# Attention and ternary FFN on eight cores: the order of the first part of the program, the place of the weight sums, and the end of the FFN bursts

**Profile.** The page is one execution under the profiler, slowest core; times in us unless marked ns, Lnnn a source line. Parts: engine busy times, 40 slices in busy tenths (PEclk is TensorE's granted clock), DMA queues, the critical chain, the costliest instruction groups (busy, mean ns, idle before and its releaser), DMA issues.

```text
span 1769.4 us, 36635 instructions; the slowest of 8 cores (1747.9 to 1769.4 us)
## 1 busy us (share of the span) xinstructions
PE 1565.8 (88%) x13404; PEld 605.4 (34%) x13404; DVE 801.4 (45%) x1032; ACT 1354.3 (77%) x1568; POOL 233.4 (13%) x342
## 2 busy tenths in 40 slices
PE   3876789996677789799999999999999999999988
PEld 1333344542122224233334333334333334333333
DVE  4416778873887848723222332323323223232333
ACT  2435568844699896799996899986999976999920
POOL 1110111121002000211110011110111110121111
PEclk9987899998799999899999899999999999999989
DMA  9953555489658413511110111110111210421037
GB/s 178 235 195 114 172 165 193 155 226 294 223 160 250 165 43 120 161 54 61 55 61 25 31 54 56 61 55 1 55 58 52 61 55 14 119 78 67 26 113 250
DMA packets 57236, 199.57 MB, mean 113 GB/s; under 512 B 8164, under 2 KB 14308, under 8 KB 55272
## 3 DMA queue, kind: packets, MB, share of 16 engines
q1 hardware_dynamic: 28360, 111.24, 20.7%
q0 software_dynamic: 28704, 86.00, 16.5%
HBM read 152.12 MB, written 45.09 MB: 111 GB/s over the span
## 4 chain that ended last, share of the span: by engine, by line
ACT 41%; PE 28%; issue 11%; DMA 8%; DVE 8%; SPq 1%; ACTq 1%; DVEq 0%; POOL 0%; POOLq 0%
ACT PTW L794 39%; PE pw L1344 12%; PE pw L1208 4%; PE pw L1184 3%; DMA twb<-wupT 2%; PE pw L1196 2%; DMA hb<-wdnT 2%; DMA q_sc<-kst 2%; PE pt L1166 2%; DVE asum L920 1%; PE pw L1381 1%; PE pw L1279 1%; DVE stat L865 1%; PE pw L1258 1%; DVE cacc L907 1%
## 5 line engine op out<-in xcount | busy, mean ns | idle before, releaser
L794 ACT ACTIVATE PTW<-pw 128x1024 bf16<-128x1024 f32 x1024 | 978.5, 1022 | 59.5 <-PE pw L1260 54.3
L1258 PE MATMUL pw<-qT,ktg 64*128 64x512 bf16 x1024 | 393.6, 388 | 56.5 <-ACT PTW L794 54.3
L1260 PE MATMUL pw<-qT,ktg 64*128 64x512 bf16 x1024 | 396.5, 390 | 0.0
L1279 PE MATMUL pw<-PTW,vg 128*32 128x512 bf16 x4096 | 321.6, 391 | 7.7 <-DVE rd L1039 7.7
L1344 PE MATMUL pw<-xf,wup 128*128 128x512 bf16 x1024 | 222.3, 379 | 2.1 <-ACT hT L802 2.1
L1258 PEld LDWEIGHTS pw<-qT,ktg 64*128 64x128 bf16 x1024 | 94.3, 93 | 371.5 <-issue 339.5
L1362 PE MATMUL pw<-wdn_b,hT 64*128 64x512 bf16 x1600 | 220.0, 376 | 0.0
L1288 PE MATMUL pw<-PTW,ones_bf 128*32 128x512 bf16 x2048 | 202.9, 386 | 0.0
L619 POOL DMA_DIRECT2D recs<-rd x128 | 64.8, 512 | 640.1 <-DVE rd L1041 638.3
L1344 PEld LDWEIGHTS pw<-xf,wup 128*128 128x128 fp8e4 x1024 | 99.6, 98 | 124.6 <-issue 5.6
L802 ACT ACTIVATE hT<-pw 128x512 bf16<-128x512 f32 x128 | 76.0, 597 | 84.7 <-PE pw L1344 84.7
(11 more groups left out here) (131 smaller groups left out, 1554.5 us busy)
## 6 DMA issues: line engine op xcount, KB each, us to landing
xbuf<-x_rot SPq DMA_DIRECT2D x14, 2048.0 KB, 11.1
twb<-wdnT SPq DMA_DIRECT2D x28, 512.0 KB, 3.9
twb<-wupT SPq DMA_DIRECT2D x27, 512.0 KB, 8.7
hb<-wupT SPq DMA_DIRECT2D x24, 512.0 KB, 5.1
kt_sc<-kst POOLq DMA_DIRECT2D x16, 512.0 KB, 9.0
vp_sc<-vst POOLq DMA_DIRECT2D x16, 512.0 KB, 6.8
hb<-wdnT SPq DMA_DIRECT2D x16, 512.0 KB, 18.8
recs<-rd POOLq DMA_DIRECT2D x128, 64.0 KB, 1.9
```

Of the source, the lines that this page charges most:

```text
L794: s.activation(PTW[n % NPT][:, :], pW[n % 2][:, :], AF.Exp, bias=0.0, scale=SCALE).then_inc(a_e, 1)
L1258: t.matmul(pW[n % 2][:, 0:QTS], ktg[0:64, kc * 128:(kc + 1) * 128], qT[g % 2][0:64, col:col + QTS], start=True, stop=True)
L1260: t.matmul(pW[n % 2][:, 512:512 + QTS], ktg[64:128, kc * 128:(kc + 1) * 128], qT[g % 2][64:128, col:col + QTS], start=True, stop=True).the ...
L1279: ins = t.matmul(pNum[quad * 32:quad * 32 + 32, 0:QTS], vg[:, kc * 128 + quad * 32:kc * 128 + quad * 32 + 32], PTW[n % NPT][:, hd * 512:hd ...
```

**Starting point.**

- time, median of 3 runs: 1766.85 us (1766.23 to 1767.26)
- the profiled execution: its own time: 1771.14 us
- its span, slowest core (core 5): 1769.4 us
- spans of the cores: 1747.9 to 1769.4 us
- busy share PE / ACT / DVE / POOL: 88% / 77% / 45% / 13%
- mean granted TensorE clock, die 0 / die 1: 0.962 / 0.959
- ACT exponentials (PTW<-pw), 1024 of them: 978.5 us busy, 1022 ns each by the page

**Task.**

```python
# x (2, 8192, 1024); 16 heads of 64; REDUCTION 2; d_ff 4096; all float32
xn = layernorm(x)
q  = xn @ q_w.T + q_b
xd = depthwise_conv1d(xn over rows, 3 taps, stride 2, padding 1) + conv_b
k, v = xd @ k_w.T + k_b, xd @ v_w.T + v_b               # 4096 rows
att = softmax(q k^T / 8) v ; attn = att @ out_w.T + out_b
def ternary_linear(x, w):
    alpha = mean(|w|);  w_t = sign(w) * (|w| > 0.5 * alpha)
    return (x / rms(x)) @ w_t.T
ffn = ternary_linear(gelu(ternary_linear(xn, w_up)), w_down)
return x + attn + ffn
```

**Modification.**

- The front has a regular order: the queries of all four own units, then keys and values of groups 0 to 7. Before, keys and values of group 0 stood between the queries.
- The four halo rows (the row before each quarter) are loaded, normalised and transposed behind the first unit instead of ahead of it; the first transpose waits for the identity matrix alone.
- The query weights come in three pieces (256, 256 and 512 columns) instead of two halves; the key and value weights are loaded behind units 2 and 3 of x. The stores of the queries move from GpSimd's queue to SyncE's and get semaphores of their own.
- VectorE's 32 weight sums of the front begin in group 1 (two in each of groups 1 to 4) instead of group 5; SyncE loads their tiles between the units of x. The first threshold's product is not set before step 7.
- In a burst ScalarE leaves the last two of 16 squares to VectorE, which also folds the sum of squares from 1024 to 512 columns; TensorE sums it with 4 products instead of 16, at step UPC+3 instead of UPC+1, and ScalarE reads it at UPC+4. The down products begin at steps 115, 217, 317 and 417 instead of 116, 216, 316 and 416.

```diff
-FRONT = ([("Q", 0), ("Q", 1), ("K", 0), ("Q", 2), ("V", 0), ("Q", 3)]
-         + [(k, n) for n in range(1, NGR) for k in ("K", "V")])
+FRONT = [("Q", u) for u in range(4)] + [(k, n) for n in range(NGR) for k in ("K", "V")]
...
-DNC = ((116, 212), (216, 312), (316, 412), (416, 513))
-FRONT_SUMS = {("K", 5): {7: 1}, ("V", 5): {3: 1, 4: 1, 5: 1, 6: 1, 7: 1}, ("K", 6): {1: 1, 3: 1, 5: 1, 6: 1, 7: 1},
-              ("V", 6): {g: 1 for g in range(1, 8)}, ("K", 7): {g: 1 for g in range(1, 8)},
-              ("V", 7): {g: 1 for g in range(7)}}
+DNC = ((115, 212), (217, 312), (317, 412), (417, 513))
+FRONT_SUMS = {("V", 5): {3: 1, 4: 1, 5: 1, 6: 1, 7: 1}, ("K", 6): {6: 2, 7: 1},
+              ("V", 6): {g: 1 for g in range(2, 8)}, ("K", 7): {1: 1, 3: 1, 4: 1, 6: 1, 7: 1},
+              ("V", 7): {1: 1, 3: 1, 4: 1, 6: 1, 7: 1}}
+for _n in range(1, 5):
+    FRONT_SUMS["V", _n] = {6: 1, 7: 1}
...
+ACT_SQUARES = 14
...
             if v == 40:
+                c = max(c, 6)
                 ev["thr0"] = c
...
     def sp_program(e):
-        for vec, t in ((x_halo, xh), (ident_in, ident_sb[:, :])):
-            e.dma_start(out=t, in_=vec[:, :]).then_inc(d_small, 16)
+        e.dma_start(out=ident_sb[:, :], in_=ident_in[:, :]).then_inc(d_id, 16)
         for a in range(NB):
...
+        e.wait_ge(a_hn, 1)
+        e.wait_ge(d_qw[2], 16)
+        load_unit(2)
+        e.wait_ge(a_norm, NB)
+        load_unit(3)
+        for u in range(2):
+            for h in range(2):
+                store_queries(u, h)
+        e.wait_ge(a_norm, 2 * NB)
+        e.wait_ge(d_x[0], 16)
+        load_unit(4)
...
-        e.wait_ge(*q_free)
-        for v in range(len(VL)):
+        ahead = {6: (0, 1, 2), 10: (3, 4), 12: (5, 6), 14: (7, 8)}
+        for u in range(6, NU):
+            e.wait_ge(a_norm, NB * (u - 2))
+            load_unit(u)
+            if u == 6:
+                e.wait_ge(*q_free)
+            for v in ahead.get(u, ()):
+                load_visit(v)
+        for v in range(9, len(VL)):
...
     def pool_program(e):
-        e.wait_ge(d_xa[0][1], 16)
-        out, in_ = half_cols(qwT, qwT_in, 0)
-        e.dma_start(out=out, in_=in_).then_inc(d_qw[0], 16)
-        e.wait_ge(d_xa[1][1], 16)
-        out, in_ = half_cols(qwT, qwT_in, 1)
-        e.dma_start(out=out, in_=in_).then_inc(d_qw[1], 16)
-        e.wait_ge(d_xa[1][NB - 1], 16)
-        e.dma_start(out=bass.AP(kwT, 0, [[G * D, 128], [D, G], [1, D]]),
-                    in_=kwT_in[:, :].rearrange("(g p) c -> p g c", p=128)).then_inc(d_kw, 16)
+        for i, (s, lo, hi) in enumerate(((d_xa[0][1], 0, 256), (d_xa[0][NB - 1], 256, 512), (d_xa[1][1], 512, D))):
+            e.wait_ge(s, 16)
+            out, in_ = q_cols(lo, hi)
+            e.dma_start(out=out, in_=in_).then_inc(d_qw[i], 16)
...
                 for fc in range(FG):
                     gelu(u, fc)
-                    if fc % 2 == 1 and fc >= 3:
+                    if fc % 2 == 1 and fc >= 3 and fc // 2 - 1 < ACT_SQUARES:
                         square(u, fc // 2 - 1)
-                square(u, FG // 2 - 1)
...
+            v.wait_ge(v_acc, 15 * u + k - 1)
+            if k < ACT_SQUARES:
+                v.wait_ge(a_sq, ACT_SQUARES * u + k + 1)
             else:
-                v.wait_ge(a_sq, 16 * u + k + 1)
-                v.wait_ge(v_acc, 15 * u + k - 1)
-                v.tensor_add(hacc[:, :], hacc[:, :], squares_buf(u, k)[:, :]).then_inc(v_acc, 1)
+                v.wait_ge(a_g, FG * u + 2 * k + 2)
+                pair = hT[:, 2 * k * QTS:(2 * k + 2) * QTS]
+                v.tensor_tensor(squares_buf(u, k)[:, :], pair, pair, ALU.mult).then_inc(v_sq, 1)
+                v.wait_ge(v_sq, 2 * u + k - ACT_SQUARES + 1)
+            v.tensor_add(hacc[:, :], hacc[:, :], squares_buf(u, k)[:, :]).then_inc(v_acc, 1)
+            if k == FG // 2 - 1:
+                v.wait_ge(v_acc, 15 * (u + 1))
+                v.tensor_add(hacc[:, 0:512], hacc[:, 0:512], hacc[:, 512:1024]).then_inc(v_fold, 1)
...
-            t.wait_ge(v_acc, 15 * (u + 1))
+            t.wait_ge(v_fold, u + 1)
             take_aux(c)
             for j in range(QSUB):
-                for h in range(2):
-                    ins = t.matmul(aux[:, j:j + 1], hacc[:, h * 512 + j * 128:h * 512 + j * 128 + 128],
-                                   ones_sq[:, 0:1], start=(h == 0), stop=(h == 1))
+                ins = t.matmul(aux[:, j:j + 1], hacc[:, j * 128:(j + 1) * 128],
+                               ones_sq[:, 0:1], start=True, stop=True)
...
-        for u in range(2):
-            for a in range(NB):
-                turn(u, a)
-            for og in range(G):
-                query(u, og)
-        for og in range(G):
-            keys(0, og)
+        for a in range(NB):
+            turn(0, a)
+        for og in range(G):
+            query(0, og)
+            if og == 0:
+                turn_halo()
+            if og >= 4:
+                turn(1, og - 4)
+        for og in range(G):
+            query(1, og)
         for a in range(NB):
             turn(2, a)
         for og in range(G):
             query(2, og)
-        for i in range(G):
-            value_rows(0, i)
-        for a in range(NB):
-            turn(3, a)
+            if og >= 6:
+                turn(3, 2 * og - 12)
+                turn(3, 2 * og - 11)
         for og in range(G):
             query(3, og)
-        for n in range(1, NGR):
+        for n in range(NGR):
             for og in range(G):
                 keys(n, og)
-                if n == 1:
-                    turn(4 + og // 4, og % 4)
...
-                if c == UPC[u] + 1:
+                if c == UPC[u] + 3:
                     square_sums(u, c)
```

More of the change, by code:

```diff
@@ L328, in build_nc @@
     d_xa = [sems(f"d_xa{u}_", NB) for u in range(2)]
-    d_qw, d_kw, d_vw = sems("d_qw", 2), sem("d_kw"), sem("d_vw")
+    d_qw, d_kw, d_vw, d_id = sems("d_qw", 3), sem("d_kw"), sem("d_vw"), sem("d_id")
     d_small, d_x = sem("d_small"), sems("d_x", 3)
@@ L357, in build_nc @@
     d_at, d_af = sem("d_at"), sem("d_af")
+    v_fold, v_sq = sem("v_fold"), sem("v_sq")
     p_up, a_g, a_sq, v_acc, p_ss, a_l2, a_e2, v_rms, v_r2 = (
@@ L361, in build_nc @@
     d_yt, d_y = sems("d_yt", 4), sems("d_y", 4)
-    SMALL = 7 * 16
+    SMALL = 6 * 16
     def n_slot(n, slot, of=2):
@@ L370, in build_nc, with kst_done @@
     x_stored = [(d_xo[0], 32), (d_xo[1], 32)]
-    kv_stored = ([(d_kst[i], 16 * n_slot(NKST, i, 3)) for i in range(3)]
+    def kst_done(k):
+        if k < 8:
+            return d_qst[k % 3], 16 * (k // 3 + 1)
+        return d_kst[k % 3], 16 * (k // 3 + 1 - n_slot(8, k % 3, 3))
+    kv_stored = ([kst_done(NKST - 1 - i) for i in range(3)]
                  + [(d_vst[i], 16 * n_slot(2 * NGR, i, 3)) for i in range(3)])
@@ L383, in sub_rows, with q_cols @@
         return t[u * UR:(u + 1) * UR, :].rearrange("(p a) c -> p a c", a=NB)[:, a, :]
-    def half_cols(t, src, h):
-        return (bass.AP(t, h * 512, [[G * D, 128], [D, G], [1, 512]]),
-                src[:, h * 512:(h + 1) * 512].rearrange("(g p) c -> p g c", p=128))
+    def q_cols(lo, hi):
+        return (bass.AP(qwT, lo, [[G * D, 128], [D, G], [1, hi - lo]]),
+                qwT_in[:, lo:hi].rearrange("(g p) c -> p g c", p=128))
     aux = pF[0]
@@ L401, in sp_program @@
                         in_=x_rot[0:UR, :].rearrange("(p a) c -> p a c", a=NB)[:, a, :]).then_inc(d_xa[0][a], 16)
-        for vec, t in ((q_b, qb_sb), (k_b, kb_sb), (v_b, vb_sb), (conv_b, cb_sb), (conv_w, cw_sb)):
-            e.dma_start(out=t[:, :], in_=vec[:, :]).then_inc(d_small, 16)
+        for vec, t in ((x_halo, xh), (q_b, qb_sb[:, :]), (k_b, kb_sb[:, :]), (v_b, vb_sb[:, :]),
+                       (conv_b, cb_sb[:, :]), (conv_w, cw_sb[:, :])):
+            e.dma_start(out=t, in_=vec[:, :]).then_inc(d_small, 16)
         e.wait_ge(d_xa[0][NB - 1], 16)
@@ L408, in sp_program, with load_unit @@
                         ).then_inc(d_xa[1][a], 16)
[L409 to L418, removed]
+        def load_unit(u):
             e.dma_start(out=xbuf[u % 3][:, :],
@@ L421, in sp_program, with store_queries @@
                         ).then_inc(d_x[u % 3], 16)
+        def store_queries(u, h):
+            k = KST["Q", u] + h
+            e.wait_ge(a_acc, FIRST["Q", u] + 4 * h + 4)
+            e.dma_start(out=q_sc[h * 512:(h + 1) * 512, u * UR:(u + 1) * UR].rearrange("(g p) c -> p g c", p=128),
+                        in_=kst[k % 3][:, :]).then_inc(d_qst[k % 3], 16)
+        e.wait_ge(a_hn, 1)
[9 more added lines that the diff above has]
+        load_unit(4)
+        for h in range(2):
+            store_queries(2, h)
+        e.wait_ge(a_norm, 3 * NB)
+        load_unit(5)
+        for h in range(2):
+            store_queries(3, h)
         def load_visit(v):
@@ L526, in kst_landed @@
             for h in range(2):
-                k = KST[kn] + h
-                e.wait_ge(d_kst[k % 3], 16 * (k // 3 + 1))
+                e.wait_ge(*kst_done(KST[kn] + h))
```

(122 more changed lines are left out.)

6 lines of the change are left out of this document (3 added, 3 removed).

**Outcome.** The kernel now needs 3.5% less time.

The changed kernel takes 1701.68 us (median of 4 runs, 1695.95 to 1719.38) against 1766.54 us of the kernel before measured beside it; the ratio is 0.9648, with a 95% interval of 0.9594 to 0.9702. That is 3.5% faster. The profiled execution took 1701.41 us, with a span of 1699.9 us on its slowest core (core 0); before it was core 5 with 1769.4 us. In the experiments the ratios leave out runs in which one die was disturbed, and the medians do not, so ratios are given there.

A forecast was written before the change was run, and what follows sets the result against it. TensorE was taken as bound by work's arrival in the first 230 us, later by waits for weight sums and sums of squares. Gains of 46 + 10 + 18 = 74 us gave 1693 us, between 1672 and 1722.

The forecast's parts named there:

- The front: First 230 us: even groups of 32 to 35 us put the keys of group 2 near 184 us, 46 us earlier.
- The first threshold: TensorE's threshold product waits 18.7 us for VectorE's weight sums; earlier sums give back about 10 us.
- The start of the queries: Start of the front: taking the halo off, 7.6 us of wait, starts the queries about 6 us earlier, at 26.
- dense transfers: Query phases: they end near 115 us with some waiting for x, as DMA share is 0.82 at 243 GB/s, bytes unchanged.
- The strongest way to the other side: Front: late key and value weights start group 0 keys near 170 us, gain lost, about 1771 us; chance of slower 0.02.
- The burst ends: Four attention burst ends: shorter waits, fewer square products, two squares off ScalarE; 4.5 us each, 18 in all.
- most of the 3.5 us of products that sum the squares: At each burst end on TensorE: most of the 3.5 us of square products vanish, with the wait of 4 us.

**Why the prediction was right, and where it was not.**

**The main cause of the 65 us.** The kernel became faster, 1766.5 to 1701.7 us, mainly because the new order of work on VectorE, ScalarE and TensorE keeps TensorE busy in the first 230 us: four query phases, then keys and values of one group after the other. The first exponential of the attention came 55.1 us earlier. With the new order but the old transfers (query stores, key and value weights) it came 49.0 us earlier than before, and the time was 0.9641 of before. With the old order and only the query stores and the value weights moved it came 7.6 us earlier, and the time was 0.9982 of before, no measurable difference. The two gains add up to within 2 us of the 55.1. The kernel with the new order also kept three smaller parts of the change: the halo rows behind the first unit, the query weights in three pieces, and the early weight sums. No run separates the first two from the regular order. The start of the queries, 7.3 us earlier (25.1 instead of 32.4 us), most likely belongs to them rather than to the order of the groups: TensorE waited 7.6 us for the halo before, and that wait is gone. The early sums are no part of the gain ahead of the first exponential: with them put back it came 2.5 us earlier still.

**How the old order lost the time.** Before, TensorE was idle for 26.8 of the 76 us from 155 to 231 us, and the largest part of the chain of waits there ran through VectorE and ScalarE. In the keys and values of groups 0 and 1 of the changed kernel (107.4 to 172.3 us) it is idle for 2.5 us. The timeline of PE of the kernel before has there

```profile
164.33 0.38 PE L1196 MATMUL pw<-xdT,kwT_sb 128*128 128x512 bf16 x1 [2.63 <-DVE xdT L912]
167.34 0.59 PE L1196 MATMUL pw<-xdT,kwT_sb 128*128 128x512 bf16 x1 [2.63 <-DVE xdT L912]
...
209.64 1.01 PE L1166 MATMUL pt<-ident_sb,nbuf 128*128 128x128 bf16 x8 [8.54 <-ACT nbuf L698]
210.44 3.15 PE L1208 MATMUL pw<-vwT_sb,xdT 128*128 128x512 bf16 x8
216.36 1.01 PE L1166 MATMUL pt<-ident_sb,nbuf 128*128 128x128 bf16 x8 [2.77 <-ACT nbuf L698]
```

Two of the first key products waited 2.63 us each for a convolution (xdT), and each of the last rows' transposes, with the value products behind it, waited 8.54 or 2.77 us for a normalised row (nbuf): these are the two kinds of stall of this stretch, 5.3 and 20.2 us in all. By the program's order, other steps of VectorE and ScalarE stood between. Eight value products take 3.15 us behind such a wait at 210.44 us, and 1.89 us in the changed kernel. The granted clock is 0.84 of full from 155 to 231 us before and 1.00 in the keys and values of groups 0 and 1 after; so before a part of the time is at the lower of the two levels of 1.2 and 2.4 GHz, after waits of 2.8 to 8.5 us. Not each wait did it: the key product behind the first 2.63 us, at 164.33, still took 0.38 us. Between the first query product and the keys of group 2 the gaps shrank by 37 us and the clock gave back 14 us of TensorE's busy time (146.5 to 132.5 us). The Trainium skill, page "TensorE: Matmul & The Clock Gate", section "HAM oscillation — how this bites in real kernels", describes a kernel in which the waits between groups of matmuls throttle the array, so that the next group starts at half rate. The trace agrees for the value products: 3.15 us behind the waits, 1.89 us without them.

**The front, predicted 46 us, measured 58 on the slowest cores (55 at the first exponential over all).** The forecast was that an even front brings the keys of group 2 46 us forward. The direction and the reason held; the size was too small. The prediction let the queries end at 115 us with waits for x, and gave 32 to 35 us to each of the next two groups, so keys of group 2 at 184 us. They start at 172.3: the queries end at 107.4, and the two groups take 33.4 and 31.5 us. The prediction took dense transfers (a share of 0.82 and 243 GB/s between 80 and 120 us) as a bound near its limit; the changed kernel moves 288 GB/s in the same 40 us. So 243 GB/s was not the ceiling. The start was forecast at 26 us and came at 25.1.

**The strongest way to the other side did not come about.** It was that key and value weights issued behind units 2 and 3 arrive late and push the keys of group 0 to 170 us. They started at 107.4 us: the value weights did take 45.4 us to land, but they were issued at 52.6 and needed at 121. On moving the query stores to another queue the Trainium skill, page "DMA: Bandwidth & Descriptors", section "Issuing engines are not separate DMA queues", says that transfers of different engines run on the same 16 DMA engines and interleave. The kernel of the old order with its query stores on the other queue gained 7.6 us of the 55, which does not contradict this but does not test it alone, as the value weights moved too.

**The first threshold, predicted 10 us, measured 8.** The forecast was that earlier weight sums give back about 10 us of one wait. TensorE waited 18.7 us before and 6.0 us after for VectorE's first 32 weight sums. With the sums late again and all else new it waited 14.2 us on core 0 and the attention's first 64 exponentials took 7.6 us longer. The sums in the early groups appear to cost the front 2.5 us in turn, which the prediction left out; the net is 5.1.

**The burst ends, predicted 18 us, measured 3.5 or less: this is the term that was mis-sized.** The prediction counted 4.5 us for each of four bursts and nothing else. With the burst ends put back alone, the last exponential ended 3.5 us later, and 2.3 us later counted from each kernel's first exponential. For the second, third and fourth burst the size nearly holds, 4.0, 3.3 and 4.3 us. One step in it missed: most of the 3.5 us of products that sum the squares should have vanished, but they fell to half. The program has 8 of these products before and 4 after (not 16 and 4), which the trace lists as 16 and 8:

```profile
718.45 3.54 PE L1330 MATMUL pw<-ones_sq,hacc 128*128 128x1 f32 x16 [5.29 <-DVE hacc L1088]
651.58 1.84 PE L1325 MATMUL pw<-ones_sq,hacc 128*128 128x1 f32 x8 [2.64 <-DVE hacc L1081]
```

Two things took back most of what the three bursts gave.

First, the first burst became 2.1 us longer than with the burst ends put back (1.3 us longer than before) instead of 4.5 us shorter. Behind it VectorE still had to make the last ternary weights, and the copy that frees the bank of the attention's sums stands behind them in its program. The timeline of DVE of the changed kernel, core 0:

```profile
643.27 1.22 DVE L1076 TENSOR_TENSOR obc<-hT 128x1024 f32<-128x1024 bf16 x1
...
647.79 1.22 DVE L1076 TENSOR_TENSOR rd<-hT 128x1024 f32<-128x1024 bf16 x1
649.11 1.23 DVE L1078 TENSOR_TENSOR hacc<-hacc,rd 128x1024 f32<-128x1024 f32 x1
650.44 0.69 DVE L1081 TENSOR_TENSOR hacc<-hacc 128x512 f32<-128x512 f32 x1
651.05 0.75 DVE L1007 TENSOR_SCALAR tb<-twb,nthr 128x1024 bf16<-128x1024 f32 x1
...
662.52 1.28 DVE L1010 SCALAR_TENSOR_TENSOR wdn_b<-twb,thr,tb 128x1024 bf16<-128x1024 f32 x1
663.72 0.74 DVE L1046 TENSOR_SCALAR dg<-ident_sb,r1c 128x128 bf16<-128x128 bf16 x4
664.37 0.68 DVE L1023 COPY rd<-pw 128x512 f32<-128x512 f32 x1
```

and TensorE and ScalarE at the same place:

```profile
665.20 1.04 PE L1275 MATMUL pw<-PTW,vg 128*32 128x512 bf16 x8 [10.82 <-DVE rd L1023]
...
667.91 4.74 ACT L793 ACTIVATE PTW<-pw 128x1024 bf16<-128x1024 f32 x5 [11.86 <-PE pw L1256]
```

What TensorE and ScalarE gained at the burst's end they lose again in these waits of 10.82 and 11.86 us, and the two squares of 1.22 us and the fold of 0.69 us, new on VectorE, lengthen its chain. With the two squares of the first burst given back to ScalarE the stretch from the last exponential ahead of it to the eighth behind it was 77.9 instead of 80.0 us.

Second, 4.5 us are lost between the last burst and the last exponential (180.3 us against 175.8). By the program's order, moving the down products' start from step 416 to 417 puts the end of their third group into step 463; VectorE takes it behind the block's sums of step 464, and TensorE waits; its longest wait there is 2.8 us, 6.8 us in three waits on core 0. With the start back at 416 alone the stretch was 178.0 us. That explains half; where the other 2.2 us go was not settled.

**The sum.** Predicted were 46 us for the front, 10 for the first threshold and 18 for the bursts, 74 us in all. By medians of the cores it is 55.1 to the first exponential, 8.1 to the 65th, 5.0 from there to the last exponential and 2.4 given back in the output projection, which no run here explains; the kernels with the same output projection differ by more, 74.2 to 78.3 us from the last exponential to the end. That makes 65.8 us. The front's term was 9 to 12 us too small and the bursts' 14 or more too large, so the forecast time was near the measured 1701.7 us partly by luck: two errors cancelled.

**What to carry to other kernels.**

Where several engines run fixed programs, look for stretches in which each product waits a few us for one element-wise step: here a regular order that gives every engine the same pattern per group was worth far more than moving transfers (49.0 against 7.6 us), and part of it was TensorE's clock. Before work goes from a busy engine to an idle one at some point of the program, read what the second engine still has in its queue at that very point, and what stands behind it. When a pace of work is shifted by one step, check which of its ends now falls on the same step as another periodic piece.

**What the runs showed that was not expected.**

- The changed front moved 288 GB/s between 80 and 120 us with a DMA share of 1.02, where 243 GB/s at a share of 0.82 had looked nearly full. The kernel before had a share of 1.03 between 32 and 98 us at 238 GB/s, so the share alone does not tell the rate.
- With the old transfers in the new order one query store took 39.0 us to land and ScalarE lost 23.1 us to query stores on one core. Its first exponential was 12 us later, but the median of the cores only 6.0: the price of such a transfer differs much between cores with the same program.
- VectorE's square of a 128 x 1024 bf16 tile into float32 took 1.22 us and ScalarE's 1.05 us, so the move of a square does not shorten the work, it only moves it.
